# Second node tile of h transposed in VectorE blocks and crossed through DRAM, first tile on TensorE, all turns in a new order

## The diff under test

- The second tile of h (nodes 128 to 255) no longer goes to TensorE. After its relu (now a step of its own, h1) VectorE transposes it in 32x32 blocks (hB1), SyncE stores the result to DRAM (H) and loads it back with the blocks crossed (G). ScalarE takes the high part from there and GpSimd the low part.
- The first tile is transposed by four TensorE transposes into bank 0 alone, and its high and low part cover all 512 features of 128 nodes.
- The steps Pa, Pm, Pb now split by node tile: Pa is the whole product of the first tile, Pm and Pb are the second tile's two high-left passes and its low-left pass.
- The set-up buffers of the raw weights serve as the buffers of the crossing once the weights are split; the product of w and a moves to lane 3's hid.
- The turns of all engines and of SyncE, and the order of the set-up loads and steps, are new.

```diff
--- before.py
+++ after.py
-ONCE_SP = """dW1, dbet, dw0, dW2, db1, dgam, dc2, da, dWT, dc1, dC1, dC3, db2, dw, dc3, dC2"""
-TURNS_SP = """w a0 w x0 a1 w w w w w w x1 w w w a2 w w w w w x2 a3 x3 t0 b0 a0 t1 b1 x0 o0 a1 t2 b2 x1 o1 t3 b3 a2 x2 o2
...
+ONCE_SP = """dW2, dbet, dgam, db1, da, dW1, dC1, dc1, db2, dC3, dw, dC2, dw0, dWT, dc3, dc2"""
+TURNS_SP = """w w a1 w w w w w w w a0 x0 w x1 w w w a2 w w w x2 a3 x3 H0 G0 H1 G1 H2 G2 t0 b0 a0 t1 b1 H3 G3 x0 o0 a1 t2
+    b2 H0 G0 x1 t3 o1 b3 a2 H1 G1 x2 t0 o2 b0 a3 H2 G2 x3 t1 o3 b1 a0 H3 G3 x0 t2 o0 b2 a1 H0 G0 x1 t3 o1 b3 a2
...
-STEPS_PE = """Ka, K, Z, U1a, U1, U0, hT0, hT1, Pa, Pm, Pb, ya, y, Z1a, Z1, X1a, X1, S2a, S2, X2a, X2, S3a, S3, o3a, o3,
...
+STEPS_PE = """Ka, K, Z, U1a, U1, U0, hT0, Pa, Pm, Pb, ya, y, Z1a, Z1, X1a, X1, S2a, S2, X2a, X2, S3a, S3, o3a, o3, GTa,
+    GT, agga, P1, agg, s_row, Ra, R, Oa, O"""
...
-TURNS_PE = """000w000110 0w00010011 1221120010 0112001001 2200200211 w211200120 1001133212 0131100303 3023231122
...
+TURNS_PE = """w000000011 w012210101 2100w22212 0010013200 1003120020 0112112300 1010110331 1301132200 2200112121
...
-STEPS_SC = """aTh, BHh, BHl, xh, Kh, Zh, hTh0, h, hTh1, Vh, x1, x1h, Z1h, X1f, X1h, S2h, X2f, X2h, S3h, x2, x2h, x2Th,
...
+STEPS_SC = """aTh, BHh, BHl, xh, Kh, Zh, h1, h0, hTh0, hTh1, Vh, x1, x1h, Z1h, X1f, X1h, S2h, X2f, X2h, S3h, x2, x2h,
+    x2Th, GTh, P1c, x3, tanh, x3h, exp, Ah, Rh, out"""
...
-STEPS_DV = """HT, Be, dmax, drec, Dn, Kl, Zl, Upre1, Upre0, hTl0, bnh, aggrh, hTl1, V, t1, bn1, aggr1, nb1, Z1l, S2l, S3l,
...
+STEPS_DV = """HT, Be, dmax, drec, Dn, Kl, Zl, Upre1, Upre0, hB1, bnh, hTl0, aggrh, V, t1, bn1, aggr1, nb1, Z1l, S2l, S3l,
+    degc, t2, x2B, bn2, aggr2, nb2, rdeg, GTl, u, t3, bn3, aggr3, sv, nb3, leaky, A, Rl, qinv, q, t4, bn4,
...
-STEPS_GP = """aTl, Bel, w_col, xl, rsh, Vl, xb, rs1, x1l, x1b, X1l, X2l, rs2, x2l, x2Tl, rs3, s8, x3l, Al, rs4"""
...
+STEPS_GP = """aTl, Bel, w_col, xl, xb, hTl1, rsh, Vl, rs1, x1l, X1l, x1b, X2l, rs2, x2l, x2Tl, rs3, s8, x3l, Al, rs4"""
...
@@ -183,6 +186,8 @@
         stored = per_lane(lambda q: sem(f"stored{q}"))
         blocks_out = per_lane(lambda q: sem(f"blocks_out{q}"))
         blocks_back = per_lane(lambda q: sem(f"blocks_back{q}"))
+        h_out = per_lane(lambda q: sem(f"h_out{q}"))
+        h_back = per_lane(lambda q: sem(f"h_back{q}"))
         const_set = sem("const_set")
         ones_set = sem("ones_set")
         sum_column_set = sem("sum_column_set")
@@ -248,7 +253,10 @@
         HIDDEN, HALVED, WHOLE = range(3)
         eps_sum = {HIDDEN: FH * EPS_LN, HALVED: F * EPS_LN / 4, WHOLE: F * EPS_LN}
 
-        wa_scratch = raw_W1[:, :, 0:F]
+        wa_scratch = hid[LANES - 1][:, 0:T, :]
+        h_turned = [v.rearrange("p a b -> p (a b)")[:, 0:FH] for v in (raw_W1, gW2, raw_W2, raw_WT)]
+        h_scratch = per_lane(lambda q: nc.dram_tensor(f"h_blocks{q}", [P, FH], F32).ap())
+        h0_T = [bank[q][0].rearrange("p t f -> p (t f)").rearrange("p (k n) -> p k n", k=TH) for q in range(LANES)]
         x3_left = [[v[:, :, 0:P] for v in rows[q]] for q in range(LANES)], [[v[:, :, P + 1:2 * P + 1] for v in rows[q]]
                                                                             for q in range(LANES)]
         B = 32
@@ -259,6 +267,9 @@
         x2_T = per_lane(lambda q: [v[:, :, :].rearrange("p t n -> p (t n)")
                                    .rearrange("p (t k n) -> p t k n", t=T, k=T) for v in K[q]])
         x2_parts = per_lane(lambda q: [v.rearrange("p t k (a b) -> p (t k) a b", a=S) for v in x2_T[q]])
+        h_parts = [[v[:, :, P:2 * P].rearrange("p k (a b) -> p k a b", a=S) for v in big[q]] for q in range(LANES)]
+        h_crossed = [v.rearrange("p a b -> p (a b)")[:, FH:2 * FH] for v in (raw_W1, gW2, raw_W2, raw_WT)]
+        h_home = [h_crossed[q].rearrange("p (a k b) -> p k a b", a=S, b=B) for q in range(LANES)]
         x2_home = per_lane(lambda q: crossed[q].rearrange("p (a c b) -> p c a b", a=S, b=B))
 
         banks1 = [bank[q][1] for q in range(LANES)]
@@ -329,8 +340,17 @@
                 sp.dma_start(crossed[q].rearrange("p (a e) -> p a e", a=S),
                              scratch[q].rearrange("(a b) (s e) -> (b s) a e", b=B, s=S)).then_inc(blocks_back[q], 16)
 
+            def h_away(q, it):
+                sp.wait_ge(*after("hB1", q, it))
+                sp.dma_start(h_scratch[q][:, :], h_turned[q]).then_inc(h_out[q], 16)
+
+            def h_home_again(q, it):
+                sp.wait_ge(h_out[q], it.count(16, 16))
+                sp.dma_start(h_crossed[q].rearrange("p (a e) -> p a e", a=S),
+                             h_scratch[q].rearrange("(a b) (s e) -> (b s) a e", b=B, s=S)).then_inc(h_back[q], 16)
+
             set_up, moves = iter(names(ONCE_SP)), {"a": load_adj, "x": load_x, "o": store, "t": blocks_away,
-                                                   "b": blocks_home}
+                                                   "b": blocks_home, "H": h_away, "G": h_home_again}
             played = {kind: [0] * LANES for kind in moves}
             once = {
                 "dW1": load("W1", raw_W1, tiles(W1T, T)), "db1": load("b1", b1_t[:, :], over_rows(b1, FH)),
@@ -475,33 +495,35 @@
                 pe.wait_ge(*after("Zl", q, it))
                 product([(0, ps[q][:, 0, :], True, True)], op[q], W1p, T, FH).then_inc(pe_done[q], 1)
 
-            def h_transpose(b):
-
-                def step(q, it):
-                    pe.wait_ge(*after("Upre0", q, it))
-                    pe.wait_ge(*after("Upre1", q, it))
-                    for f in range(T * b, T * b + T):
-                        for t in range(T):
-                            last = nc.tensor.transpose(bank[q][b][:, f % T, t * P:(t + 1) * P],
-                                                       h512[q][:, t, f * P:(f + 1) * P], ident[:, :])
-                    last.then_inc(pe_done[q], 1)
-                return step
+            def p_tile(q, m, passes, start=True, stop=True):
+                for i, j in passes:
+                    for k in range(TH):
+                        last = nc.tensor.matmul(
+                            bank[q][0][:, m, :], big[q][i][:, k, m * P:(m + 1) * P], W2p[j][:, k, :],
+                            start=start and (i, j, k) == (*passes[0], 0),
+                            stop=stop and (i, j, k) == (*passes[-1], TH - 1))
+                return last
+
+            def h_transpose(q, it):
+                pe.wait_ge(*after("Upre0", q, it))
+                for f in range(TH):
+                    last = nc.tensor.transpose(h0_T[q][:, f, :], h512[q][:, 0, f * P:(f + 1) * P], ident[:, :])
+                last.then_inc(pe_done[q], 1)
 
             def p_start(q, it):
 
                 weights_split(it, "W2")
                 pe.wait_ge(*after("hTl0", q, it))
-                product(tiles(q), big[q], W2p, range(0, T), F, stop=False).then_inc(pe_done[q], 1)
+                p_tile(q, 0, LEFT_HIGH, stop=False)
+                p_tile(q, 0, LEFT_LOW, start=False, stop=False).then_inc(pe_done[q], 1)
 
             def p_middle(q, it):
                 pe.wait_ge(*after("hTh1", q, it))
-                product(tiles(q), big[q], W2p, range(T, TH), F, passes=LEFT_HIGH, start=False,
-                        stop=False).then_inc(pe_done[q], 1)
+                p_tile(q, 1, LEFT_HIGH, start=False, stop=False).then_inc(pe_done[q], 1)
 
             def p_end(q, it):
                 pe.wait_ge(*after("hTl1", q, it))
-                product(tiles(q), big[q], W2p, range(T, TH), F, passes=LEFT_LOW, start=False)\
-                    .then_inc(pe_done[q], 1)
+                p_tile(q, 1, LEFT_LOW, start=False).then_inc(pe_done[q], 1)
 
 
             def of(v):
@@ -594,7 +616,7 @@
             play(TURNS_PE, PE, ONCE_PE, {
                 "sums": w2_sums,
                 "Ka": k_start, "K": k_end, "Z": z_product, "U1a": u_first, "U1": u_second,
-                "U0": u_third, "hT0": h_transpose(0), "hT1": h_transpose(1), "Pa": p_start, "Pm": p_middle,
+                "U0": u_third, "hT0": h_transpose, "Pa": p_start, "Pm": p_middle,
                 "Pb": p_end, "o3a": o3_start, "o3": o3_end, "P1": p1_product, "s_row": s_row, "Ra": r_start,
                 "R": r_end, "Oa": out_start, "O": out_end, "vT": v_transpose, "sums2": wt_sums, **chain})
 
@@ -699,18 +721,20 @@
                     last.then_inc(sc_done[q], 1)
                 return step
 
-            def hidden_relu(q, it):
-
+            def hidden_relu(t):
+
+                def step(q, it):
+                    act.wait_ge(*after("hT0" if t == 0 else "Upre1", q, it))
+                    nc.scalar.activation(h512[q][:, t, :], h512[q][:, t, :], ACT.Relu).then_inc(sc_done[q], 1)
+                return step
+
+            def hidden_high_0(q, it):
                 act.wait_ge(*after("hT0", q, it))
-                act.wait_ge(*after("hT1", q, it))
-                nc.scalar.activation(hid[q][:, :, :], hid[q][:, :, :], ACT.Relu).then_inc(sc_done[q], 1)
-
```

(98 more changed lines are left out.)

## What the kernel has to compute

```python
def _L0_gnn_ref(x, adj, W1, b1, gamma, beta, W2, b2):
    ...
    h = jax.nn.relu(hypergraph_conv(x, adj, W1, b1))
    h = layer_norm(h, gamma, beta)
    y = hypergraph_conv(h, adj, W2, b2)
    return y + x
...
x = _layernorm(x + _L0_gnn_ref(x, adj, ...), axis=-1)
x = _layernorm(x + _L1_gnn_ref(x, adj, ...), axis=-1)
x = _layernorm(x + _L2_gnn_ref(x, adj, L2_gnn_W), axis=-1)
x = _layernorm(x + _L3_gnn_ref(x, adj, L3_gnn_w, L3_gnn_a), axis=-1)
```

## The kernel as it stood

| | |
|---|---|
| TensorE busy | 869.8 us (97%) |
| VectorE busy | 738.1 us (83%) |
| ScalarE busy | 671.7 us (75%) |
| GpSimd busy | 630.0 us (70%) |
| mean granted TensorE clock | 0.988 of full speed |
| DMA engines, mean busy share of queue 1 | 16.1% |
| chain of work that ended last | TensorE 86%, VectorE 7%, ScalarE 4% |
| crossing of x2 by DRAM, issue to landing (median) | store 2.0 us, crossed load 2.9 us, 256 KB each |
| load of one adjacency matrix, issue to landing | 3.1 us, 256 KB |

### Its profile

How to read it: one execution, slowest core, us unless ns; L and a number is a source line. 1 busy time by engine, 2 the same in 40 slices (tenths; PEclk the granted TensorE clock), 3 DMA queues, 4 the chain that set the end, 5 groups by cost and what they waited for, 6 DMA issues and landing times.

```text
span 893.8 us, 18740 instructions
## 1 busy us (share of the span) xinstructions
PE 869.8 (97%) x6762; PEld 838.6 (94%) x6762; DVE 738.1 (83%) x2263; ACT 671.7 (75%) x1319; POOL 630.0 (70%) x726
## 2 busy tenths in 40 slices
PE   7899999999999999999999999999999999999985
PEld 6899999999999999999999999999999999999984
DVE  3968888988888888888898888888888888877587
ACT  4666788777788777778877778877777887677665
POOL 5665777777777777777677777777777767766654
PEclk7999999999999999999999999999999999999989
DMA  7101111111011121101111101111110111111111
GB/s 205 55 25 36 48 37 59 61 59 47 28 47 60 60 61 48 48 30 55 61 60 60 40 33 48 60 61 59 48 48 26 60 61 61 48 36 37 36 36 48
DMA packets 51709, 46.82 MB, mean 52 GB/s; under 512 B 3362, under 2 KB 47138, under 8 KB 51618
## 3 DMA queue, kind: packets, MB, share of 16 engines
q1 hardware_dynamic: 51618, 45.63, 16.1%
HBM read 28.84 MB, written 16.78 MB: 51 GB/s over the span
## 4 chain that ended last, share of the span: by engine, by line
PE 86%; DVE 7%; ACT 4%; issue 1%; POOL 1%; DMA 0%; POOLq 0%; ACTq 0%; SPq 0%; DVEq 0%
PE ps L366 73%; PE ps L545 5%; PE ps L554 4%; PE ps L485 3%; DVE hid L1001 1%; DVE stats L896 1%; PE ps L586 1%; DVE op_low L870 1%; ACT cur L625 1%; DMA adj<-in_adjT_dram 0%; DVE hid L882 0%; ACT op_high L649 0%; DVE ps L980 0%; PE ps L393 0%; DVE tmp L1019 0%
## 5 line engine op out<-in xcount | busy, mean ns | idle before, releaser
L1071 POOL TENSOR_TENSOR rows_low<-cur,rows_high 128x512 fp32r<-128x512 f32 x128 | 153.8, 1201 | 68.6 <-ACT rows_high L642 38.3
L1148 POOL TENSOR_TENSOR small<-small,minus_half 128x2 f32<-128x2 f32 x160 | 111.0, 694 | 118.7 <-DVE small L905 112.9
L1071 POOL TENSOR_TENSOR op_low<-hid,op_high 128x512 fp32r<-128x512 f32 x96 | 123.7, 1289 | 43.0 <-ACT op_high L649 42.8
L687 ACT ACTIVATE op_high<-ps 128x512 fp32r<-128x512 f32 x160 | 95.6, 598 | 76.1 <-PE ps L366 45.1
L870 DVE TENSOR_TENSOR op_low<-ps,op_high 128x512 fp32r<-128x512 f32 x160 | 106.5, 666 | 11.6 <-ACT op_high L687 11.4
L625 ACT ACTIVATE cur<-tmp,small 128x256 f32<-128x256 f32 x128 | 70.0, 594 | 32.1 <-DVE small L914 32.1
L697 ACT ACTIVATE hid<-ps,c_t 128x256 f32<-128x256 f32 x128 | 53.6, 474 | 32.3 <-PE ps L366 32.3
L896 DVE BATCH_NORM_STATS2 stats<-tmp 128x6 f32<-128x256 f32 x192 | 71.6, 416 | 1.1
L914 DVE TENSOR_SCALAR small<-small 128x1 f32<-128x1 f32 x256 | 42.4, 207 | 32.5 <-POOL small L1148 32.3
L1001 DVE SCALAR_TENSOR_TENSOR hid<-hid 128x512 f32<-128x512 f32 x32 | 35.5, 1110 | 37.3 <-ACT hid L722 37.2
L649 ACT ACTIVATE op_high<-hid 128x512 fp32r<-128x512 f32 x96 | 60.7, 633 | 7.3 <-DVE hid L934 5.3
(11 more groups left out here) (181 smaller groups left out, 3109.2 us busy)
## 6 DMA issues: line engine op xcount, KB each, us to landing
adj<-in_adjT_dram SPq DMA_DIRECT2D x32, 256.0 KB, 3.1
cur<-in_x_dram SPq DMA_DIRECT2D x32, 256.0 KB, 2.7
blocks<-hid SPq DMA_DIRECT2D x32, 256.0 KB, 2.0
hid<-blocks SPq DMA_DIRECT2D x32, 256.0 KB, 2.9
out_dram<-hid SPq DMA_DIRECT2D x32, 256.0 KB, 2.1
tmp<-in_C_dram SPq DMA_DIRECT2D x3, 256.0 KB, 7.0
raw_W<-in_W1T_dram SPq DMA_DIRECT2D x1, 512.0 KB, 3.7
raw_W<-in_W2T_dram SPq DMA_DIRECT2D x1, 512.0 KB, 6.5
```

The lines of the kernel that those rows point to most:

```text
L687: nc.scalar.activation(op[q][0][:, :, :], bank[q][0], ACT.Copy).then_inc(sc_done[q], 1)
L1071: return nc.gpsimd.tensor_tensor(dst, whole, f32(high), ALU.subtract)
L1148: nc.gpsimd.tensor_tensor(col(q, RS), mv(q)[:, :, 1], minus_half[:, :], ALU.pow)\
```

## On the chip

The kernel needs nearly the same time, 0.16% more.

The changed kernel takes 894.51 us (median of 15 runs, 891.76 to 896.36), the kernel before 893.08 us (15 runs). The ratio is 1.0016, with a 95% interval of 1.0010 to 1.0023: no faster, and by a little over one microsecond slower.

The account below looks back on a forecast made before the run. The prediction took TensorE to set the pace, busy all the time at full clock from 450 to 550 us. It summed 893.6 - 12.6 (transposes) + 2 (start) = 883.0 us, range 877 to 894.

Parts of the forecast that it names:

- Four transposes are 12.6 us: TensorE's queue: four of eight transposes of h per graph leave, 0.40 us per graph, 12.6 us over 32 graphs.
- What leaves TensorE's queue shortens the span one for one: TensorE sets the pace, so work removed from its queue shortens the span equally, if other engines still arrive in time.
- At the start I give 2 us of loss: Start: first adjacency comes behind about 2.3 MB of constants, but 5 us of weight sums go ahead; 2 us lost.
- The path is hidden in the middle, and the tail loses nothing: Lane's path from U to P grows about 8 us, hidden in some 107 us per round; tail loss nothing.
- The strongest way to the other side: Longer lane and VectorE at 88% make TensorE wait half a microsecond per graph, 16 us; near 898 us; slower 0.18.

## Looking back

### Why the prediction was wrong

**Main cause.** The late start and the way of h through DRAM together. The forecast was a fall by 10.6 us to 883 us; measured were 894.51 us against 893.08 us. TensorE was spared what was forecast, and two losses took it back. The first is the start: the new order loads the first graph late. The first adjacency was issued at 8.1 instead of 1.2 us and landed at 16.3 instead of 5.2 us; the first graph product began at 19.8 instead of 9.0 us, and TensorE idled 15.0 instead of 8.6 us of the first 50. With only the loads and set-up steps of the start reordered so that the first graph comes first, the kernel took 889.47 us, 0.67% under the kernel before, where the full change is 0.16% over it: 0.83%, or 7.4 us by the ratios, 5.0 us by the medians. The second is the way of h through DRAM: without its two transfers the changed kernel took 890.21 us, 6.6 us less by the ratios, 4.3 us by the medians. The intervals of the two overlap, so which is the larger is not shown. With both removed the kernel took 885.32 us.

**"Four transposes are 12.6 us."** Right in size. Eight took 0.79 us of the queue and four take 0.35; TensorE's busy time fell by 11.6 us, and the middle, the 24 graphs between the 4th and the 28th, went from 635.0 to 625.0 us, 0.42 us each.

**"What leaves TensorE's queue shortens the span one for one."** Only in the new order, and only in the middle. With four transposes left out of the old kernel and nothing else changed, the time fell by 0.82% (7.3 us) and the middle by 0.21 us per graph. TensorE then waited 0.2 us per graph for a low part from VectorE, a wait of its weight loads that its busy share does not show. In the changed kernel that wait is gone, and the middle gained 0.42 us per graph: the new order of turns goes with the other half of the gain.

**"At the start I give 2 us of loss."** This step failed: the term was put at 2 us and measured 5 to 7 us. It set the later adjacency against the 5 us of weight sums that now run ahead of it, without working out when the adjacency lands. The order of the issues alone, with eleven ahead of it, some of them 1 us or longer, moved its issue by 6.9 us; its landing then took 8.2 us where it had taken 4.0. (The issues ahead of it come to 2.2 MB by the profile, lane 1's adjacency among them, not the 2.3 MB of constants of the forecast. That these bytes slow the landing is likely, but was not tested.) The first product moved by 10.9 us, the sums cover 5 of it, and with the first graph loaded first the mark of the 4th graph comes 5.9 us earlier.

Part of the start's loss may be the clock's. In the changed kernel TensorE's mean granted clock over the first 50 us was 0.83, against 0.90 before: after 7.6 us of idling the clock stood at 0.50 of full speed, the lower of its two levels (1.2 GHz instead of 2.4), from 20 to 30 us, under the first graph's work. The Trainium skill, "TensorE: Matmul & The Clock Gate", section "What's actually happening", says that idle lowers the clock and sustained work releases it again. The trace agrees in that, as from 40 us on, with TensorE busy, the clock is back at 1.00. But the difference in the mean is not shown to come from the late start. The same late start without the transfers of h had 0.90, after 7.5 us of idling, and three kernels with the early start had 0.90, 0.86 and 0.83.

**"The path is hidden in the middle, and the tail loses nothing."** This step failed too, and against the sum it is at least as large an error: a term put at nothing that measured 4.3 to 6.6 us. The lane has time for the path on average, but the turns are fixed, and a late landing holds ScalarE, which then holds another lane. At one such place the crossed load landed after 5.0 us, ScalarE's evacuation of another lane followed it, and TensorE's product followed that. Without the transfers TensorE's waits for that evacuation between 150 and 750 us fall from 3.8 to 0.2 us, and transfers fall from 9% to 1% of the chain of work that ended last. The middle took 622.7 to 625.0 us in four profiles with the transfers and 620.1 and 621.0 us in two without, the end 114.3 to 115.4 us and 113.4 us. The forecast compared averages (VectorE 88%, GpSimd 77%, 8 us in a round of 107 us) instead of asking which in-order queue stands before the landing. VectorE and GpSimd themselves came out as forecast, 87.7 and 76.2 us of 100 (88 and 77 forecast); neither was the limit.

**The strongest way to the other side** named a slowdown to 898 us by waits of half a microsecond per graph in the middle. TensorE did wait there, but 3.8 us in 600, some 0.16 us per graph, and the middle gained; the time came out on that side by the start and the end.

**Left open.** Of the end's loss, 3 us in the profiles and more against an execution of the kernel before without its stretch of low clock, the transfers explain 1 to 2 us; issuing the crossed load ahead of the load of x brought at most 1 us. With the early start and without the transfers the kernel took 885.3 us, 0.81% under the kernel before, still not the 12.6 us: 4.2 us of TensorE's waiting for VectorE's set-up of W2 stood in that start. A start that avoids this was not tried. Why some landings take 5 us instead of 2.8 was not isolated. Nor was the clock: its mean was 0.982 to 0.990 in 15 executions of the changed kernel, 0.988 to 0.998 in 21 of the kernel before and 0.988 to 0.995 in 12 of the kernels with the early start. In the kernel before 0.001 of it goes with 0.3 us, so by estimate some 2 us of the comparison of changed and unchanged go with the clock, and part of what the early start brings may too.

### What to carry to other kernels

A steady-state gain and a new order are two changes: work out the arrival of the first operands from the order of the issues before pricing the rest, because 5 to 7 us at the start took back half or more of the 10 us that 0.42 us per graph brought. With fixed turns, look at a transfer's slowest landing (here 5.3 us, median 2.8) and at what stands behind the engine that waits for it, as here it held another lane; turns with more margin were not tried. And compare kernels by marks of progress, and over several executions: a busy share of 99.98% hid a wait of 0.2 us per graph here, and the same turns gave marks that differed by 2 us.

### What the runs showed of the hardware

- TensorE's records overlap so far that 22 waits of 0.2 us in 600 us leave its busy share at 99.98% or above; they show only in the waits of its weight loads.
- A float32 transpose of 128x128 lasts 0.27 us in its record, but costs the queue 0.10 us among others of its kind. The Trainium skill, "TensorE: Matmul & The Clock Gate", section "Part 4: PE-mode transpose", gives about 275 ns in a kernel's context, for bf16; the trace's 0.27 us for float32 agrees, and is not the cost.
- VectorE's block transpose of 128x512 took 1.06 us for x2 in the kernel before, and in the changed kernel 1.09 us for x2 and 1.12 us for h.
- The same turns can run at another clock: with the same late start and 7.5 to 7.6 us of idling before the first graph product, TensorE's mean granted clock over the first 50 us was 0.83 in one kernel's profile and 0.90 in another's.
